# Squares of five more weight blocks taken in the attention stage, and the feed-forward's weight splits reordered

### Which function is being tuned?

```python
# x: 3327 rows of 256; adj: 3327 x 3327
x = x + graph_attention(layernorm(x), adj)           # att @ (h @ fc_w + fc_b)
x = x + capacity_ffn(layernorm(x))                   # 64 router experts, top 2, at most 256 entries each
    # h = gelu(x @ w1.T + b1)    w1 1024 x 256;   y = h @ w2.T + b2    w2 256 x 1024
    # all experts share w1 and w2; the gate of a row is the sum of its kept probabilities
x = x + relu(adj/deg @ h @ W_neigh.T + b_neigh + h @ W_self.T + b_self)
x = x + experts_ffn(layernorm(x))                    # 8 experts, top 2, W1 256 x 1024, W2 512 x 256
```

### What was edited?

The squares of w1 (blocks 24 and 25), w2 (26 and 27) and wsn (28) move into the attention: these weights are appended to the array of expert weights and go through `block_of` as five more blocks, two blocks at each of the row tiles 22, 23 and 24; b1 is loaded in the attention and squared after the last tile. The matmuls with ones then stand first in `capacity_ffn`. Five pairs instead of six are prepared ahead of the chunks, w1 is split after pair 1, w2 is split in chunk 0 and wsn in chunk 2.

```diff
+W1_AT, W2_AT, WSN_AT, B1_AT, BLOCKS = 24, 26, 28, 29, 29
+BLOCK_AT = {t: [t] for t in range(T)}
+for t, n in ((T - 4, T), (T - 3, T + 1), (T - 2, T + 2)):
+    BLOCK_AT[t].append(n)
...
@@ attention, SyncE
-                if has_block(t - 3):
-                    wait(sp, block_squared, t - 3)
-                    sp.dma_start(block_of[:, :].unsqueeze(1), dram["ew"][:, ds(t - 3, 1), :]).then_inc(block_in, 16)
+                for n, at in enumerate(blocks_at(t - 3)):
+                    wait(sp, block_squared, blocks_done(t - 3, n))
+                    sp.dma_start(block_of[:, :].unsqueeze(1), dram["ew"][:, ds(at, 1), :]).then_inc(block_in, 16)
@@ attention, ScalarE, iteration(t, u)
-                if has_block(t):
-                    settled(act, exp_waits, (block_in, 16 * t + 16))
-                    nc.scalar.activation(block_of[:, :], block_of[:, :], ACT.Square,
-                                         accum_out=t_sq[:, ds(t, 1)]).then_inc(block_squared, 1)
+                for n, at in enumerate(blocks_at(t)):
+                    if n == 0:
+                        square_block(t, n, at)
                 if live(t):
                     hi(t, u, 3)
                 if live(t + 3):
                     no_edge(t + 3, 1 - u)
+                for n, at in enumerate(blocks_at(t)):
+                    if n == 1:
+                        square_block(t, n, at)
+                if isinstance(t, int) and t == T:
+                    act.wait_ge(b1c_in, 16)
+                    act.wait_ge(block_squared, BLOCKS)
+                    nc.scalar.activation(block_of[:, 0:MF], parameters["b1c"][:, :], ACT.Square,
+                                         accum_out=t_sq[:, B1_AT:B1_AT + 1]).then_inc(block_squared, 1)
@@ capacity_ffn
-AHEAD = 6
+AHEAD = 5
...
@@ TensorE
+            pe.wait_ge(unit_set, 3)
+            squares = t["e_sq"]
+            nc.tensor.matmul(psY[0][:, 0:BLOCKS + 1], unit[:, :], squares[:, :], start=True, stop=True)
+            for n in range(2):
+                mm = nc.tensor.matmul(psY[0][:, BLOCKS + 1:BLOCKS + 3], unit[:, :], squares[:, W1_AT + n:W2_AT + 1 + n:2],
+                                      start=(n == 0), stop=(n == 1), skip_group_check=True)
+            mm.then_inc(summed, 1)
             turn(0)
             turn(1)
             pe.wait_ge(r_in, 16)
             route(0)
             turn(2)
             route(1)
-            pe.wait_ge(unit_set, 3)
-            pe.wait_ge(squared, 4)
-            nc.tensor.matmul(psY[0][:, 0:4], unit[:, :], squares[:, :], start=True, stop=True).then_inc(summed, 1)
-            nc.tensor.matmul(psY[0][:, 4:4 + E_BLOCKS], unit[:, :], t["e_sq"][:, :], start=True, stop=True,
-                             skip_group_check=True).then_inc(summed, 1)
@@ ScalarE
+            act.wait_ge(summed, 1)
+            nc.scalar.activation(norms[:, :], psY[0][:, 0:BLOCKS + 3], ACT.Sqrt).then_inc(rooted, 1)
             norm.deviation(act)
             front(0)
             front(1)
-            (squares of w1, b1, w2, wsn; front(2); root of the sums; front(3))
+            act.wait_ge(w1_in, 16)
             act.wait_ge(scale_chain, SCALES)
             nc.scalar.activation(w1p[0][:, :, :], w1[:, :, :], ACT.Copy, scale=w_scale[:, 0:1]).then_inc(w_hi, 1)
+            front(2)
+            front(3)
             front(4)
-            (w2 hi; front(5); wsn hi)
             for c in range(NCH):
                 gelu(c, 0)
                 gelu(c, 1)
                 gelu_hi(c, 0)
+                if c == 0:
+                    (w2 hi)
+                if c == 2:
+                    (wsn hi)
                 row_work(4 * c)
@@ VectorE
             normalise(0)
             normalise(1)
+            weight_scales()
             front_lo(0)
             normalise(2)
             front_lo(1)
             normalise(3)
-            weight_scales()
+            weight_lo(0, w1, w1p)
             take_logits(0)
             front_lo(2)
+            normalise(4)
             take_logits(1)
-            normalise(4)
-            weight_lo(0, w1, w1p)
             front_lo(3)
             take_logits(2)
-            normalise(5)
             front_lo(4)
             take_logits(3)
-            weight_lo(1, w2, w2p)
-            front_lo(5)
-            take_logits(4)
-            row_weight_scales()
-            row_weight_lo()
...
                 gelu_lo(c, 0)
                 if c == 0:
+                    weight_lo(1, w2, w2p)
                     expert_scales()
+                    row_weight_scales()
+                if c == 2:
+                    row_weight_lo()
                 row_work(4 * c)
```

More of the change, by code:

```diff
@@ L133, in __call__ @@
         self.eng.wait_ge(self.sem, self.count)
+F0 = 1024
+MF = F0 // P
 CK = [(c, min(c + 4, T)) for c in range(0, T, 4)]
@@ L141, with blocks_at, blocks_done @@
 E_BLOCKS = 24
+W1_AT, W2_AT, WSN_AT, B1_AT, BLOCKS = 24, 26, 28, 29, 29
+BLOCK_AT = {t: [t] for t in range(T)}
+for t, n in ((T - 4, T), (T - 3, T + 1), (T - 2, T + 2)):
+    BLOCK_AT[t].append(n)
+def blocks_at(t):
+    return [t] if not isinstance(t, int) else BLOCK_AT.get(t, [])
+def blocks_done(t, n):
+    return t + n if not isinstance(t, int) else sum(len(BLOCK_AT[i]) for i in range(t)) + n
 LOG_P_SCALE = 15 * math.log(2.0)
@@ L153, in attention @@
         sem = semaphores(nc, ctx)
-        X, ident, stats, t_sq = t["X"], t["ident"], t["stats"], t["e_sq"]
+        X, ident, stats, t_sq, parameters = t["X"], t["ident"], t["stats"], t["e_sq"], t
         G = sb("G", [P, T, 2 * D], F16)
@@ L211, in attention @@
         x_ready, stats_done = sem("b_x"), sem("b_stats")
-        block_in, block_squared = sem("b_block_in"), sem("b_block_squared")
+        block_in, block_squared, b1c_in = sem("b_block_in"), sem("b_block_squared"), sem("b_b1c_in")
         block = ctx.enter_context(nc.Block())
@@ L219, in live @@
             return not isinstance(t, int) or 0 <= t < T
-        def has_block(t):
-            return not isinstance(t, int) or 0 <= t < E_BLOCKS
         @block.sync
@@ L231, in _ @@
                 sp.dma_start(adjf[u][:, :], adjv[u, :, :]).then_inc(adj_in[u], 16)
+            sp.dma_start(t["b1c"][:, :], dram["b1c"]).then_inc(b1c_in, 16)
             sp.wait_ge(pad_set, 4)
@@ L326, in no_edge, with square_block @@
                                      scale=-EDGE_SCALE).then_inc(mask_ready, 1)
+            def square_block(t, n, at):
+                settled(act, exp_waits, (block_in, 16 * blocks_done(t, n) + 16))
+                nc.scalar.activation(block_of[:, :], block_of[:, :], ACT.Square,
+                                     accum_out=t_sq[:, ds(at, 1)]).then_inc(block_squared, 1)
             def exponent(t, u):
@@ L637 @@
 CAP = 256
-F0 = 1024
-MF = F0 // P
 CH = 2 * P
 NCH = NP // CH
-AHEAD = 6
+AHEAD = 5
 E1 = 8
@@ L675, in capacity_ffn @@
         w2p = [part(MF * D).rearrange("p (m d) -> p m d", m=MF) for _ in range(2)]
-        b1, b2 = sb("b1", [P, MF]), sb("b2", [P, D])
+        b1, b2 = t["b1c"], sb("b2", [P, D])
         G = sb("G", [P, MF, CH])
@@ L682, in capacity_ffn @@
         unit = sb("unit", [P, P])
-        squares, norms = sb("squares", [P, 4]), sb("norms", [P, 4 + E_BLOCKS])
+        norms = sb("norms", [P, BLOCKS + 3])
         wsn = part(4 * KD * D).bitcast(F32).rearrange("p (k w n) -> p k w n", k=KD, w=2)
@@ L750, in _ @@
         def _(sp):
-            sp.dma_start(w1[:, :, :], dram["w1T"].rearrange("(k p) n -> p k n", p=P)).then_inc(w1_in, 16)
-            sp.dma_start(b1[:, :], dram["b1c"]).then_inc(w1_in, 16)
+            sp.dma_start(w1[:, :, :], dram["ew"][:, W1_AT:W1_AT + 2, :]).then_inc(w1_in, 16)
             sp.dma_start(order[:, :], dram["order0"]).then_inc(c_in, 16)
@@ L756, in _ @@
             sp.dma_start(b2[:, :], dram["b2"]).then_inc(c_in, 16)
-            for n, w in enumerate(("WsT", "WnT")):
-                sp.dma_start(wsn[:, :, n, :], dram[w].rearrange("(k p) n -> p k n", p=P)).then_inc(wsn_in, 16)
+            sp.dma_start(wsn[:, :, :, :].rearrange("p k w n -> p (k w n)"), dram["ew"][:, WSN_AT, :]).then_inc(wsn_in, 16)
             for n, b in enumerate(("b_self", "b_neigh")):
@@ L763, in _ @@
                 sp.dma_start(t[name][...], dram[name]).then_inc(later_in, 16)
-            sp.wait_ge(w1_in, 32)
+            sp.wait_ge(w1_in, 16)
             sp.wait_ge(c_in, 64)
@@ L929, in _ @@
             act.dma_start(rw[:, :, :], dram["rwT"].rearrange("(k p) n -> p k n", p=P)).then_inc(r_in, 16)
-            act.dma_start(w2[:, :, :], dram["w2T"].rearrange("(k p) n -> p k n", p=P)).then_inc(w2_in, 16)
+            act.dma_start(flat_held[1].rearrange("p (k n) -> p k n", k=2), dram["ew"][:, W2_AT:W2_AT + 2, :]).then_inc(w2_in, 16)
             def front(q):
@@ L1016, in _ @@
                 gelu_hi(c, 0)
+                if c == 0:
+                    act.wait_ge(w2_in, 16)
+                    nc.scalar.activation(w2p[0][:, :, :], w2[:, :, :], ACT.Copy, scale=w_scale[:, 1:2]).then_inc(w_hi, 1)
+                if c == 2:
```

(28 more changed lines are left out.)

### What did one profiled run look like?

One profiled execution on the slowest core, in us unless ns is written; L12 is line 12 of the kernel. 1 busy time (PEld: TensorE's weight loads), 2 busy tenths in 40 slices (PEclk: granted clock), 3 DMA queues, 4 the chain that ended last, 5 costly groups with the idle time before them and its releaser, 6 DMA issues. The chain is left out here.

```text
span 1135.2 us, 23810 instructions
## 1 busy us (share of the span) xinstructions
PE 1005.2 (89%) x7840; PEld 804.0 (71%) x7840; DVE 856.2 (75%) x1942; ACT 683.0 (60%) x1079; POOL 357.4 (31%) x337
## 2 busy tenths in 40 slices
PE   5639999999999689879997999999299999999991
PEld 4539999999899579768763888888246666666651
DVE  5599999999994375877667466666568988888980
ACT  2778898989894476656743121122157777777771
POOL 0233223232323000008531044344304444444443
PEclk9859999999999789999999999999699999999995
DMA  9999999999940312220060899997713333333322
GB/s 375 247 324 289 278 295 279 286 289 284 290 136 1 115 38 75 75 75 38 1 121 1 221 216 265 243 243 209 286 38 58 58 56 54 61 54 57 58 38 24
DMA packets 77487, 174.64 MB, mean 154 GB/s; under 512 B 7888, under 2 KB 59472, under 8 KB 72400
## 3 DMA queue, kind: packets, MB, share of 16 engines
q1 hardware_dynamic: 54688, 118.82, 33.5%
q0 software_dynamic: 18128, 40.17, 19.7%
q10 hardware_dynamic: 4576, 14.42, 3.5%
HBM read 145.86 MB, written 49.68 MB: 172 GB/s over the span
## 5 line engine op out<-in xcount | busy, mean ns | idle before, releaser
L591 PE MATMUL PS<-G,PT 128*128 128x256 f16 x2028 | 234.7, 273 | 0.0
L591 PEld LDWEIGHTS PS<-G,PT 128*128 128x128 f16 x2028 | 199.0, 98 | 22.7
L1624 PE MATMUL PS<-W,X 128*128 x708 | 165.3, 384 | 4.7 <-issue 2.3
L1550 PE MATMUL PS<-own_H,adj_room 128*128 128x256 f16 x572 | 130.9, 275 | 0.0
L1548 PE MATMUL PS<-own_H,adj_room 128*128 128x257 f16 x572 | 130.9, 275 | 0.0
L1624 PEld LDWEIGHTS PS<-W,X 128*128 128x128 f16 x708 | 69.4, 98 | 85.1 <-issue 19.9
L1891 POOL DMA_INDIRECT out_dram<-X,place_i x59 | 92.2, 1563 | 98.1 <-DMA out_dram<-X,place_i 89.4
L575 PE MATMUL PS<-ident,probs 128*128 128x128 f32 x676 | 90.9, 281 | 22.6 <-ACT probs L330 16.4
L420 DVE SCALAR_TENSOR_TENSOR score<-S2low,S1low,S2row 128x3327 f32<-128x3327 f32 x25 | 106.4, 4257 | 0.0
L575 PEld LDWEIGHTS PS<-ident,probs 128*128 128x128 f32 x676 | 78.3, 145 | 28.0 <-issue 18.3
L438 DVE CUSTOM_DVE_ANT_0 score<-score,maskbias 128x3327 f32<-128x3327 f32 x25 | 90.6, 3625 | 5.4 <-DVE score L420 5.1
(11 more groups left out here) (289 smaller groups left out, 2015.4 us busy)
## 6 DMA issues: line engine op xcount, KB each, us to landing
adjf<-adj_dram SPq DMA_DIRECT2D x26, 1664.0 KB, 8.0
slot_rows<-blank SPq DMA_DIRECT2D x26, 1032.0 KB
adj_room<-adjT_dram POOLq DMA_DIRECT2D x22, 832.0 KB
block_of<-ew_dram SPq DMA_DIRECT2D x24, 512.0 KB, 5.3
adj_room<-ew_dram ACTq DMA_DIRECT2D x8, 1024.0 KB
X<-slot_rows SPq DMA_DIRECT2D x59, 129.0 KB
W<-ew_dram SPq DMA_DIRECT2D x8, 512.0 KB, 4.3
W_parts<-W SPq DMA_DIRECT2D x8, 512.0 KB, 2.9
```

The lines of the kernel that those rows point to most:

```text
L591: mm = nc.tensor.matmul(acc[u][:, 0:D], left, right, start=(j == 0 and n == 0), stop=(j == T - 1 and n == 2))
L1550: mm = nc.tensor.matmul(acc[u][:, 0:D], left, H[:, j, D + 2:2 * D + 2], start=False, stop=(j == T - 1), skip_group_check=True)
L1624: mm = nc.tensor.matmul(psHE[u][:, n * F1:(n + 1) * F1], left[u][:, k, :], W1[:, e, k, part, n * F1:(n + 1) * F1], start=(m == 0), stop=(m ...
```

### What were the times without the change?

| | us |
|---|---|
| median of three runs | 1132.81 |
| the profiled execution, its own time | 1136.97 |
| its span, first to last instruction | 1135.2 |
| TensorE busy with matmuls | 1005.2 (89%) |
| VectorE busy | 856.2 (75%) |
| ScalarE busy | 683.0 (60%) |
| GpSimd busy | 357.4 (31%) |
| mean granted TensorE clock | 0.948 of full |

### What was expected?

It took the squares-to-w1-split chain to bound the stage ahead, then five pairs, and TensorE the chunks. First output matmul -6.6, pair 5 +1.6, row norm +0.2, attention +0.4 gave -4.4 us: 1128.4 us, range 1124.5 to 1132.0 us.

### Did it help?

New time over old: 0.9941, so faster.

| | median us | span of the profiled run | ratio to before, 95% interval |
|---|---|---|---|
| before | 1133.55 (4 runs) | 1135.2 | |
| changed | 1126.68 (4 runs) | 1124.7 | 0.9941 (0.9919 to 0.9964) |
| changed, timed again beside 15 runs of before | 1126.97, before 1133.38 | 1125.1 | 0.9940 (0.9922 to 0.9958) |

A forecast was written before the change was run, and what follows sets the result against it.

The forecast's parts named there:

- its sum: Whole kernel: -6.6 + 1.6 + 0.2 + 0.4 = -4.4 us, so 1128.4 us.
- What bounds the stage: Ahead of the chunks: the chain squares, sums, scales, split of w1 is slow; inside the chunks TensorE sets the pace.
- The first hidden matmul near 395.5 us, 9 us earlier, as five pairs at 2.9 us of TensorE each set it: Ahead of the chunks: with the squares gone five pairs limit it, each about 2.9 us of TensorE at the low clock.
- The first output matmul gains only 6.6 us: Chunk 0: w2's hi and lo parts precede pairs 5 and 6 and the second gelu, leaving a gain of about 6.6 us.
- The attention pays 0.4 us for the second blocks: Attention: ScalarE waits some 3 to 4 us for each second block's load and evicts later, but has room; 0.4 us charged.
- Pair 5's work inside the chunks costs TensorE 1.6 us: Inside the chunks: TensorE does the work of pair 5 there instead of ahead, 1.6 us at full clock.
- From there the chunks run as before: From the first output matmul on: chunks unchanged, except pair 5's 1.6 us and about 0.2 us of row norm delay.

### Why was the prediction right, and where its sum was not?

The main cause of the measured 6.9 us: the squares of the feed-forward's and the aggregation's weights no longer stand between w1 and its scales, so the first hidden matmul comes 8.4 us earlier. Counted from the attention's end it is 9.1 us, of which 7.1 are left at the first output matmul and 6.0 when VectorE takes the output for the fifth time, in chunk 6. (A take is VectorE's reading of one chunk's output.) In the two profiles 1.6 us more come from a fall of TensorE's clock in chunk 6, which the kernel before had and the changed kernel had not, and 0.7 us go off again because the attention ended that much later in the one profile, by a difference that arises ahead of the second blocks. The squares moved without the new order saved 4.0 us (ratio 0.9965, 0.9952 to 0.9977); the new order without the squares moved cost 2.7 us (1.0024, 1.0006 to 1.0042). It takes both: the new order puts three pairs behind w1's split, which is no loss only where the scales are there at once.

Point by point:

- *What bounds the stage.* The prediction said that ahead of the chunks the chain squares, sums, scales, split of w1 sets the time, and inside them TensorE does. Right for the stage ahead: TensorE's wait of 3.30 us for the last square is gone, and its busy time in the first 25 us rose from 15.0 to 19.5 us. Inside the chunks it holds between the first take and the third (TensorE was busy 23.55 of 23.55 us before), but not in chunks 5 and 6, where TensorE waits for VectorE.
- *The first hidden matmul near 395.5 us, 9 us earlier, as five pairs at 2.9 us of TensorE each set it.* Measured 395.91 us. Right, and so was the reason: from the first pair's turn to the first hidden matmul TensorE was busy but for 0.5 of 12.0 us, at clock 0.50. With a sixth pair put back ahead it came 2.4 us later, so one pair costs 2.4 us and not 2.9.
- *The first output matmul gains only 6.6 us*, since w2's split moved into chunk 0. Measured 6.4 us in the span, 7.1 us from the attention's end.
- *The attention pays 0.4 us for the second blocks.* ScalarE does wait 3.2 and 3.3 us for two of the loads, as forecast, but from the tile ahead of them to its end the attention took 46.28 us before and 46.39 us after. The charge was 0.1 us at most.
- *Pair 5's work inside the chunks costs TensorE 1.6 us.* Right in kind and in size. From the first take to the third the changed kernel took 24.9 us and with pair 5 put back ahead 23.6 us, and TensorE was busy in all but 0.2 us of either; to the fourth take it was 42.3 and 40.6 us. The head start of 1.8 us that leaving pair 5 out gave at the first output matmul was gone at the fifth take (105.9 us in both). So leaving it out gained nothing up to there.
- *"From there the chunks run as before."* This is the step that failed, in two places. From the first output matmul to the first take the changed kernel took 15.9 us instead of 16.7 (with pair 5 put back ahead it took 15.9 us too), so that the gain shrank by 1.0 us and not by 1.6 up to the fifth take; 0.3 us of it is a wait of TensorE for VectorE at 419.17 us that is gone, the rest was not traced. And in chunk 6 the kernel before stood 4.98 us for VectorE, its granted clock fell (a mean of 0.65 in the 4 us behind), and VectorE's fifth and sixth take came 11.42 us apart; after the change the wait was 3.33 us, the clock stayed at 1.00 and they came 9.80 us apart. The sum had no term for these 1.6 us.

How much of the measured gain is that clock is not settled. With 32 idle matmuls put into the wait, the kernel before took 1.9 us less (ratio 0.9983, 0.9970 to 0.9996), so something of this size is lost there. But without the 1.6 us the profiles leave 6.0 us, and the interval of the measured gain (4.1 to 9.2 us) holds that as well. With the same idle matmuls the changed kernel saved 6.3 us against before (0.9944, 0.9923 to 0.9965; 7.6 us by the medians), which does not tell whether it gained by them.

Why the wait in chunk 6 was shorter can be read from the profiles. TensorE waits twice for VectorE, 2.7 us in chunk 5 and then in chunk 6. Where the clock falls at the first wait, TensorE is slower while VectorE is the one that sets the pace: from the fourth take to the fifth it is 15.6 us with the fall and without it, so the fall costs nothing, and it shortens the second wait from 5.0 to 3.3 us. So it was in both profiles of the changed kernel (mean clock from 468 to 472 us 0.77 and 0.58); in the profile of before the clock stayed at 1.00 behind the first wait and fell behind the second, where it costs 1.6 us. Which of the two comes is not fixed by the kernel: the kernel before with the idle matmuls in chunk 6 is the same program up to there, and in its profile the clock did fall at the first wait (0.60 from 472 to 476 us). So this part of the difference between the two profiles may belong to the executions and not to the change.

The Trainium skill, "TensorE: Matmul & The Clock Gate", Part 1, calls the activity window of the clock gate free-running, so that the point of a transition depends on where in it the first matmul lands. Read for a wait, that would let two equal waits end differently, and the traces agree: behind a wait of 3.33 us the clock stayed at 1.00 in two profiles of the changed kernel, and behind one of 3.32 us it fell (a mean of 0.64 in the 4 us in which the wait ends) with pair 5 put back ahead of the chunks. What is not settled is how often each kernel meets the fall over many executions; the timed runs carry no clock by stage.

### What carries over to other kernels?

A stage that prepares weights has one chain to its first matmul; ask for each operation in it whether an earlier stage with idle time on the same engine can do it. Here five squares of 1.2 us each fitted into the attention, where ScalarE had room. A new order and a moved operation can be worth nothing, or less, one without the other, so test them apart before either is credited or dropped. Work moved out of a slow stage into the one behind it is not saved if the same engine sets the pace there: leaving one pair out ahead gave 1.8 us, and doing it inside the chunks cost 1.8 us. And a wait can cost more than itself by what the clock does behind it.

### What did the runs show of the hardware?

- Matmuls that nobody reads, issued into a wait of 4.98 us, made the kernel 0.17% faster (0.04% to 0.30%). In the one profile the clock behind the wait stayed at 1.00 (before: a mean of 0.65), but there it had also fallen at the wait ahead, so the profile does not show that the idle matmuls held it.
- A fall of the clock can be free. At the first wait for VectorE, in chunk 5, it was seen in six of eight profiles; VectorE's next take came 15.6 us after the last with it and without it, and TensorE's next wait was 3.3 to 3.5 us where it had been 5.0.
- TensorE's waits of equal length ended differently: behind 3.33 us the clock stayed at 1.00 in two profiles, at 3.32 us it fell in another; at 2.7 us it fell in six profiles and not in two.
- From the sixth take to the aggregation's first matmul the eight profiles took either 122.8 us (three of them) or 124.5 us (five, both the kernel before and the changed one among them). In the window from 585 to 590 us the kernel before stood at clock 0.66. This is again a step of about 1.7 us. The two kernels with idle matmuls are among the three, but in both the clock fell at the start of the aggregation instead, whose 208 matmuls on `own_H` took 26.2 us and not 24.6. So single profiles of these kernels should be compared stage by stage and not by their spans.
